# A mixture-of-experts layer and a stencil: the border row between an image's halves, by 32-partition products on the tile itself or by transfers into a border tile

**Trace summary.** The page is one execution under the profiler, slowest core; times in us unless marked ns, Lnnn a source line. Parts: engine busy times, 40 slices in busy tenths (PEclk is TensorE's granted clock), DMA queues, the critical chain, the costliest instruction groups (busy, mean ns, idle before and its releaser), DMA issues.

```text
span 356.3 us, 6562 instructions
## 1 busy us (share of the span) xinstructions
PE 304.0 (85%) x1963; PEld 264.1 (74%) x1963; DVE 285.2 (80%) x523; ACT 252.6 (71%) x465; POOL 160.7 (45%) x136
## 2 busy tenths in 40 slices
PE   1759133899999999999999999999999988467886
PEld 0648123899999999999999999999999978122334
DVE  4896773598899889988888988998898893299991
ACT  1688213796997899699699979969978870188421
POOL 2566306144345445543533554554354413287650
PEclk9999655899999999999999999999999999699999
DMA  7904355886677787766867886776784500596832
GB/s 270 379 7 127 110 225 168 312 265 218 213 256 264 269 278 254 263 198 244 281 205 261 266 294 208 247 242 224 229 266 152 158 3 30 171 300 118 179 103 77
DMA packets 49860, 74.27 MB, mean 208 GB/s; under 512 B 3349, under 2 KB 40751, under 8 KB 49712
## 3 DMA queue, kind: packets, MB, share of 16 engines
q1 hardware_dynamic: 45104, 62.29, 53.5%
q0 software_dynamic: 4368, 11.54, 10.6%
q10 hardware_dynamic: 368, 0.20, 0.2%
HBM read 63.51 MB, written 9.31 MB: 204 GB/s over the span
## 4 chain that ended last, share of the span: by engine, by line
PE 72%; DVE 13%; DMA 6%; ACT 3%; issue 3%; POOL 1%; SPq 1%; DVEq 0%; POOLq 0%; ACTq 0%
PE psum L1005 24%; PE psum L1032 19%; PE psum L1034 10%; PE psum L998 5%; PE psum L974 2%; PE psum L1000 2%; PE psum L1027 2%; DMA t_y<-y_rows 2%; PE psum L1069 1%; DMA x_sb<-t_y 1%; PE psum L913 1%; PE psum L924 1%; DMA x_sb<-in_x_dram 1%; PE psum L1068 1%; DVE t_d1b2f L1540 1%
## 5 line engine op out<-in xcount | busy, mean ns | idle before, releaser
L798 POOL DMA_INDIRECT gathered<-h_rows,src_cur x40 | 64.9, 1622 | 123.1 <-DVE src_cur L1336 103.3
L1032 PE MATMUL psum<-w_split,hid 128*128 128x512 f32 x296 | 106.7, 403 | 1.4 <-DVE y_sb L1388 1.4
L1005 PE MATMUL psum<-slot_h,w_split 128*128 128x256 f32 x768 | 97.4, 287 | 2.3 <-DVE slot_h L1353 1.5
L1005 PEld LDWEIGHTS psum<-slot_h,w_split 128*128 128x128 f32 x768 | 95.4, 195 | 3.5 <-issue 2.9
L1034 PE MATMUL psum<-w_split,hid 128*128 128x256 f32 x296 | 82.8, 280 | 0.0
L1347 DVE TENSOR_TENSOR w_split<-raw_b,w_split 128x2048 fp32r<-128x2048 f32 x23 | 52.7, 2292 | 19.6 <-ACT w_split L622 19.6
L1032 PEld LDWEIGHTS psum<-w_split,hid 128*128 128x128 f32 x296 | 55.6, 188 | 14.1 <-issue 1.7
L654 ACT ACTIVATE hid<-relu 128x512 fp32r<-128x512 f32 (+1 forms) x92 | 51.0, 590 | 16.4 <-DVE relu L1359 16.4
L811 POOL DMA_INDIRECT y_rows<-y_sb,dst_cur x39 | 48.7, 1249 | 28.6 <-issue 11.6
L645 ACT ACTIVATE relu<-psum,b_cur 128x256 f32<-128x256 f32 x128 | 53.6, 490 | 10.8 <-PE psum L1005 9.0
L1341 DVE TENSOR_TENSOR w_split<-raw_a,w_split 128x2048 fp32r<-128x2048 f32 x23 | 52.6, 2285 | 8.8 <-DMA gathered<-h_rows,src_cur 5.9
(11 more groups left out here) (184 smaller groups left out, 395.3 us busy)
## 6 DMA issues: line engine op xcount, KB each, us to landing
raw_a<-in_L_cond_exp_w_dram SPq DMA_DIRECT2D x23, 1024.0 KB, 6.2
raw_b<-in_L_cond_exp_w_dram SPq DMA_DIRECT2D x23, 1024.0 KB, 5.6
t_y<-y_rows SPq DMA_DIRECT2D x6, 512.0 KB, 8.4
x_sb<-in_x_dram SPq DMA_DIRECT2D x4, 512.0 KB, 6.7
h_rows<-h_tok SPq DMA_DIRECT2D x16, 128.0 KB, 2.2
x_sb<-t_y POOLq DMA_DIRECT2D x4, 512.0 KB, 4.8
out_dram<-t_out SPq DMA_DIRECT2D x3, 512.0 KB, 3.0
b_all<-in_L_cond_exp_b_dram SPq DMA_DIRECT2D x1, 1024.0 KB, 10.4
```

Source lines behind the costliest of these rows:

```text
L798: pool.indirect_dma_start(out=gathered[:, par, t, :], out_offset=None, in_=h_rows, in_offset=bass.IndirectOffsetOnAxis(ap=src_cur[:, par, ...
L1005: last = pe.matmul(banks[bank][:, ST * (blk % 2):ST * (blk % 2) + rows], w_split[:, 0, par, w, at:at + P], slot_h[:, par, h, k, 0:rows], s ...
L1032: pe.matmul(out.rearrange("p (w d) -> p w d", w=2), hid[:, par, 0, blk, P * t:P * t + P], w_split[:, 1, par, :, D * blk:D * blk + D], star ...
```

**Timings so far.**

- Median of 3 runs: 357.35 us (357.21 to 358.29)
- The profiled execution: span: 356.3 us
- PE, DVE, ACT, POOL busy: 304.0, 285.2, 252.6, 160.7 us
- Granted clock of PE, 318 to 353 us: 1.00
- PE busy, 335 to 344 us: 8.10 of 9 us
- DVE busy, 335 to 344 us: 8.91 of 9 us
- PE busy, 344 to 353 us: 8.94 of 9 us

**Reference program.**

```python
# x: (8, 256, 256); first a layer norm, a style network and a top-2 mixture of 8 experts,
# x = x + y; then, on each image of 256 x 256:
Af = A_grid[None] * f[:, None]
Bf = B_grid[None] * f[:, None]
gradv_Af = _grad(Af[:, 0], 1) + _grad(Af[:, 1], 2)
gradvv_Bf = _grad2(Bf[:, 0], 1) + _grad2(Bf[:, 1], 2) + _grad(_grad(Bf[:, 2], 2), 1) + _grad(_grad(Bf[:, 2], 1), 2)
df = -gradv_Af + gradvv_Bf * 0.5
return jnp.maximum(f + df * dt[:, None, None], 0.0)
```

**Patch.** The border row is no longer fetched. The other half's tile is multiplied where it lies, by a product over the 32 partitions that hold the row (0 to 31, or 96 to 127) and the same rows of the 128x128 block; the last pair does this too, in place of the whole block. NEXT, its clearing, its transfers and its constants (256 of the columns of cst) go. The order of the last pair's products in U1 goes from half by half to both own blocks, then both others.

```diff
-            def rows_next(g):
-                ...
-                for n, (u, ready) in enumerate(((U2, t_u2), (U1, t_u1))):
-                    sp.wait_ge(ready, g + 1)
-                    for q, row in ((0, 0), (1, P - 1)):
-                        sp.dma_start(NEXT[par][2 * q + n:2 * q + n + 1, :].rearrange("p (i d) -> p i d", i=2),
-                                     ...).then_inc(next_in[par], 16)
-            rows_next(0)
             for g in range(LAST):
-                if g + 1 < LAST:
-                    rows_next(g + 1)
                 sp.wait_ge(t_relu, g + 1)
...
-            for par in range(2):
-                pool.memset(NEXT[par][:, :], 0.0).then_inc(next_clear, 1)
...
-            def rows_mm(g, q, w, v, k, i=None):
+            def rows_mm(g, q, at, rows, v, k, i=None):
                 v = v.rearrange("p (i q d) -> p q i d", i=2, q=2)
                 out = banks[2 * (g % 2) + q].rearrange("p (i d) -> p i d", i=2)
+                w = cst[rows, at:at + P]
                 if i is not None:
-                    return pe.matmul(out[:, i, :], w, v[:, k, i, :], start=False, stop=False, ...)
-                return pe.matmul(out, w, v[:, k, :, :], start=False, stop=False, ...)
+                    return pe.matmul(out[:, i, :], w, v[rows, k, i, :], start=False, stop=False, ...)
+                return pe.matmul(out, w, v[rows, k, :, :], start=False, stop=False, ...)
-            def own_rows(g, col, u):
-            def all_rows(g, col, u, i=None):
-            def next_rows(g):
+            EVERY = slice(0, P)
+            BORDER = (slice(0, 32), slice(P - 32, P))
+            def own_rows(g, col, u, i=None):
+                for q in range(2):
+                    rows_mm(g, q, col + T * q + P * q, EVERY, u[g % 2], q, i)
+            def other_rows(g, col, u, i=None):
+                return [rows_mm(g, q, col + T * (1 - q) + P * q, BORDER[q], u[g % 2], 1 - q, i) for q in range(2)]
...
             for g in range(NPAIR):
-                if g >= 1:
-                    next_rows(g - 1)
                 pe.wait_ge(t_seed, g + 1)
...
-                (own_rows if g < LAST else all_rows)(g, C_D2, U2)
+                own_rows(g, C_D2, U2)
+                other_rows(g, C_D2, U2)
...
                 if g < LAST:
                     pe.wait_ge(t_u1, g + 1)
                     own_rows(g, C_D1, U1)
+                    other_rows(g, C_D1, U1)[-1].then_inc(t_mm, 1)
             for i in range(2):
                 pe.wait_ge(t_u1, NPAIR + i)
-                all_rows(LAST, C_D1, U1, i)
+                own_rows(LAST, C_D1, U1, i)
+                for last in other_rows(LAST, C_D1, U1, i):
+                    if i == 1:
+                        last.then_inc(t_mm, 1)
```

More of the change, by code:

```diff
@@ L43 @@
 C_EDGE = C_D2 + KD * T
-C_NEXT = C_EDGE + 24
-C_ALL = C_NEXT + KD * P
+C_ALL = C_EDGE + 24
 def width(s):
@@ L95, in constants @@
     d1, d2 = stencil(T)
[L96 to L99, removed]
     c[:, C_D1:C_D1 + KD * T] = d1.T.reshape(KD, P, T).transpose(1, 0, 2).reshape(P, -1)
@@ L293, in moe_then_stencil @@
                 for n in ("t_keep", "t_kept", "t_a0f", "t_b2f", "t_d1b2f", "t_u1", "t_b0f", "t_pf", "t_out"))
-            NEXT = [own(f"t_next_{par}", [P, 2 * D]) for par in range(2)]
             FD = [psum[:, 4 + 2 * par:6 + 2 * par, :].rearrange("p b n -> p (b n)") for par in range(2)]
@@ L356, in moe_then_stencil @@
         t_open, t_seed = sem("t_open"), sem("t_seed")
-        next_clear = sem("next_clear")
-        next_in = [sem(f"next_in{par}") for par in range(2)]
         y1_added = {g: sem(f"y1_added{g}") for g in range(2, NB // 2)}
@@ L492, in _ @@
                                  y_rows_tok[c, :, 4 * g:4 * g + 4, :]).then_inc(y_in[c][g], 16)
-            def rows_next(g):
[L495 to L499, removed]
-                for n, (u, ready) in enumerate(((U2, t_u2), (U1, t_u1))):
-                    sp.wait_ge(ready, g + 1)
-                    for q, row in ((0, 0), (1, P - 1)):
-                        sp.dma_start(NEXT[par][2 * q + n:2 * q + n + 1, :].rearrange("p (i d) -> p i d", i=2),
-                                     u[par][row:row + 1, :].rearrange("p (i q d) -> p i q d", i=2, q=KD)[:, :, 1 - q, :]
-                                     ).then_inc(next_in[par], 16)
-            rows_next(0)
             for g in range(LAST):
-                if g + 1 < LAST:
-                    rows_next(g + 1)
                 sp.wait_ge(t_relu, g + 1)
@@ L1062, in _ @@
                 last.then_inc(t_open, 1)
-            def rows_mm(g, q, w, v, k, i=None):
+            def rows_mm(g, q, at, rows, v, k, i=None):
                 v = v.rearrange("p (i q d) -> p q i d", i=2, q=2)
                 out = banks[2 * (g % 2) + q].rearrange("p (i d) -> p i d", i=2)
+                w = cst[rows, at:at + P]
                 if i is not None:
-                    return pe.matmul(out[:, i, :], w, v[:, k, i, :], start=False, stop=False, skip_group_check=True)
-                return pe.matmul(out, w, v[:, k, :, :], start=False, stop=False, skip_group_check=True)
@@ L1071, in own_rows @@
-            def own_rows(g, col, u):
-                for q in range(2):
-                    at = col + T * q + P * q
-                    rows_mm(g, q, cst[:, at:at + P], u[g % 2], q)
-            def all_rows(g, col, u, i=None):
[L1077 to L1082, removed]
@@ L1084, in next_rows @@
-            def next_rows(g):
[L1085 to L1089, removed]
+                    return pe.matmul(out[:, i, :], w, v[rows, k, i, :], start=False, stop=False, skip_group_check=True)
@@ new lines, in rows_mm @@
+                return pe.matmul(out, w, v[rows, k, :, :], start=False, stop=False, skip_group_check=True)
+            EVERY = slice(0, P)
+            BORDER = (slice(0, 32), slice(P - 32, P))
+            def own_rows(g, col, u, i=None):
+                for q in range(2):
+                    rows_mm(g, q, col + T * q + P * q, EVERY, u[g % 2], q, i)
+            def other_rows(g, col, u, i=None):
+                return [rows_mm(g, q, col + T * (1 - q) + P * q, BORDER[q], u[g % 2], 1 - q, i) for q in range(2)]
@@ L1091, in added @@
             def added(g, v):
                 for q in range(2):
-                    rows_mm(g, q, ident, v[g % 2], q)
+                    rows_mm(g, q, C_IDENT, EVERY, v[g % 2], q)
             for g in range(NPAIR):
-                if g >= 1:
-                    next_rows(g - 1)
                 pe.wait_ge(t_seed, g + 1)
```

**Outcome.** Change in run time: +1.7%.

The change made the kernel slower: 363.28 us against 357.43 us before, a ratio of 1.0174 with a 95% interval of 1.0147 to 1.0201. The profiled executions have spans of 361.5 and 356.3 us.

A forecast was written before the change was run, and what follows sets the result against it. VectorE was taken to set the pace of the stencil's pairs and TensorE the end in the last pair. The terms summed as 357.35 - 0.15 + 0.17, about 357.3 us, range 355.9 to 359.3.

The forecast's parts named there:

- were hidden already: Pairs before the last: removing the small transfers' waits gains little; products with t_next had waited only 0.21 us.
- 0.43 us for every record: TensorE's stencil products: a matmul record costs about 0.43 us whatever its partitions, if only the columns streamed count.
- overlap at opposite ends of the array: Last pair: neighbouring products overlap, saving one record per pair of calls, 0.9 us in all, giving 356.5 us.
- emptying of the array at each change: TensorE's products: going from 128 to 32 partitions and back empties the array, at 0.17 us per change.
- the slow case of 359.6 us: With 0.17 us per partition change, a pair costs 9.3 us and TensorE bounds from the first pair: 357.35 + 2.2 us.
- the prediction's 0.17 us: Assumed cost per change between 128 and 32 partitions on TensorE: a lone record of 0.60 us less 0.43.
- the later release of the first half: Last pair's end: first half released 0.43 us before the second ends, not 0.86; ScalarE's results queue, about 0.2 us later.
- VectorE still set the pace: Stencil pairs before the last: VectorE's period of 8.74 us bounds; TensorE's 20 records, 8.6 us, still fit.
- held the last pair's first product up by 0.2 us at most: Last pair: U2 is written only at 343.95 us, so without transfers its products start 0.1 to 0.2 us earlier at most.

**Why the prediction was wrong.**

**The main cause of the measured time: the last pair's field came late, because the two transfers that complete it were disturbed, by a store that the change let go earlier and by a fetch of instructions.** The kernel went from 357.43 to 363.28 us. With the wait for the next pair's U1 put back ahead of the stores, and all 32-partition products kept, it took 358.66 us beside 357.76 us: of the 1.7% only 0.2% was left. In that run both disturbances were gone, as the fetch, too, had moved, to the last packets of the second transfer. In the traces the two adding transfers took 5.9 and 6.4 us to land instead of 4.9 and 4.8, and ScalarE began on the last field 13.0 us after the first was issued, not 10.4.

**The step that failed was to count the removed waits only where TensorE met them.** The prediction said that the transfers' waits "were hidden already". For the products that was right: TensorE waited for border rows in each of pairs 0 to 2 (0.47, 0.65 and 0.21 us), but VectorE set the pace. But the same waits stood ahead of the stores in SyncE's queue and kept them out of the way of GpSimd's adding transfers. Without them the first store was issued at 329.10 us rather than 332.94, 0.12 us ahead of an adding transfer. The kernel before, with its stores moved ahead of the transfers of U1's border rows, lost 1.8 us, and the adding transfer beside the store took 6.0 us instead of 4.9.

The Trainium skill, DMA: Bandwidth & Descriptors, section Queues, rings and completion order, says that each transfer engine goes round its queues packet by packet; the section Why a DMA increments its semaphore by 16 and not by 1 says that only the full count, with all the engines of the transfer, means that its data has landed. The traces fit both: a store of 512 KB beside an adding transfer of 512 KB made the latter 1.0 to 1.1 us later, and in the changed kernel everybody waited for the last five packets of the second adding transfer, after 340.4 us.

**A second part was not thought of at all: a fetch of instructions.** TensorE's list of instructions is longer with the change (1975 matmul records against 1963), so that a block's end falls earlier in the work. A block of 16 KB that was fetched after 344 us before was fetched between 338 and 341 us, in the second adding transfer. With pair 1's store held back, so that nothing but the fetch ran beside that transfer, it still took 5.8 us instead of 4.8. With 88 more instructions on TensorE the fetch came 7 us earlier, and the long landing moved with it: 7.3 us for the first transfer, 5.1 for the second. How the 2.6 us divide is thereby known roughly: about 1.0 us for pair 0's store, 1.0 us for the fetch, and 0.6 us more where pair 1's store came on top of the fetch. The fetch was not taken away singly in the total time, as the kernel meant to move it lost 3.17 us elsewhere. Nor does the list alone say when a block is fetched: with the same products, it came at 338.5 us in the changed kernel, at 336.2 us with pair 1's store held and at 339.3 us with both stores held.

The Trainium skill, Runtime: NRT & Kernel Launch, section Instruction fetch mechanics, says that an engine's instructions are refilled in blocks of 16 KiB over a DMA queue of the sequencer's own, and that the cost is mostly hidden. The block and its queue are seen here; the cost was not hidden, but fell on a data transfer, 1.0 us of it.

**The delay then cost a second time, in the clock.** TensorE stood idle for 3.07 us ahead of the last pair, and the granted clock from 347.4 to 351.0 us was 0.54, that is mostly 1.2 GHz and not 2.4; eight records took 4.66 us. With four records of no use put into the gap they took 3.01 us at a granted clock of 1.00, and the kernel 360.95 us. The prediction put the clock at no cost; the trace before had 1.00 from 318 to 353 us.

**That a 32-partition product costs as much as one over 128 partitions was too simple.** The prediction counted 0.43 us for every record, and named two things that no row showed: overlap at opposite ends of the array (faster) and emptying of the array at each change (slower). Both exist. Two own and two other calls in a row, eight records, start 2.94 us before the next group (336.23 to 339.17 us), against 3.46 us for eight records over 128 partitions (344.15 to 347.61 us). So in this order the overlap outweighs the changes, and TensorE never became the bound; the slow case of 359.6 us by that route did not come about. With the last U1 products in the order half by half, stores held, 16 records took 4.98 us instead of 3.35: there the changes win. Over 128 partitions they had taken 3.62 us; 1.36 us more for seven changes is about 0.19 us each, near the prediction's 0.17 us.

The Trainium skill, TensorEngine Tiling (Array Packing), section Key Properties, says both: tiles of the array work independently, and a change of tiling mode drains the engine. The traces fit each half: eight records in 2.94 us instead of 3.46 in the one order, 16 in 4.98 us instead of 3.62 in the other.

**The end of the kernel was rightly seen and too small.** The prediction gave 0.2 us to the later release of the first half, 0.43 us ahead of the second by its count. In the trace ScalarE's first result starts at 357.25 us, 0.03 us behind the last product's end, where before it started 0.82 us ahead of that end. From the last product's end to the end of the span it grew from 3.36 to 4.28 us, 0.9 us: ScalarE's two results follow each other (1.08 us instead of two of 0.60 us with the first hidden), and then the two last stores run together, where the first used to be under way already. With stores held this stretch took 4.43 us, 1.07 us more than before, and the last pair's products gave back 0.67 us. That is most of why that kernel is 0.2% slower than before, not faster. With the old order of the last products as well, the stretch fell to 3.68 us.

**What held:** VectorE still set the pace through pairs 0 to 2. From one U1 to the next it took 8.6 us for pair 1, as before. For pair 2 it took 9.2 us instead of 8.7, because one of its operations took 1.68 us instead of 1.21, beside an addition of GpSimd's that came late behind the first adding transfer:

```profile
336.29 2.65 POOL L840 TENSOR_TENSOR t_pf<-t_pf,t_kept 128x1024 f32<-128x1024 f32 x1
338.35 1.68 DVE L1509 TENSOR_TENSOR t_d1b2f<-t_b2f 128x1016 f32<-128x1016 f32 x1
```

That cost nothing there, as VectorE then waited 2.19 us for the field. And the border transfers themselves held the last pair's first product up by 0.2 us at most (344.15 us, with U2 written at 343.95).

What stays open: the 0.7 us by which the changed kernel's profiled run is late ahead of the disturbed transfers. With the same stores and four more records on TensorE that stretch began 1.7 us earlier, so a single trace can't assign it. It is also open how much of the total each disturbance costs by itself.

**What to carry to other kernels.**

Before taking a wait or a small transfer out of a queue, list what stands behind it in that queue: what goes earlier now, and which transfer on the critical path it will run beside. In this case the waits for the small transfers cost next to nothing, and the stores that they had held back cost 1.8 us when let go early in the old kernel. Keep 32-partition products of opposite ends side by side and in one block, as each change to and from 128 partitions costs; and at the end of a kernel count from the last product to the last store, since releasing two halves together cost 0.9 us.

**What the runs showed of the hardware.**

- A fetch of one 16 KB block of TensorE's instructions, in the midst of a 512 KB transfer, delays its landing by about 1.0 us with no other traffic (5.8 against 4.8 us): a few packets of the transfer come after all others, as if one of the 16 engines had been held. With the stores held the fetch started beside the transfer's last packets only, and it landed in 5.1 us. Where the fetch falls depends in part on how many instructions TensorE has behind it; 88 more moved it by some 7 us.
- A lower clock behind a gap cost 1.6 us on top of the gap: after 3.07 us without work (changed kernel) and after 2.43 us (pair 1's store held) TensorE needed 4.66 and 4.59 us for eight records that take 3.01 us with the stores held, where it had idled 1.21 us before them. With the 88 instructions added, a gap of 1.44 us was followed by 4.66 us (granted clock 0.63), and a later one of 1.31 us by 3.01 us.
- Pairs of 32-partition products at opposite ends of the array overlap in part: four such records occupy 1.2 us, the changes included (2.94 less four times 0.43), where four over 128 partitions occupy 1.7 us.
- One of VectorE's operations, the difference t_d1b2f of two parts of t_b2f, takes 1.21 us where GpSimd is idle, and ends about 1.1 us after GpSimd's addition where it starts before that addition is done. It took 1.68 us in the changed kernel (GpSimd done at 338.94 us, VectorE at 340.03) and 2.49 us with the 88 instructions (340.80 and 341.88 us). The two operations ahead of it, which ran beside the same addition, kept their 1.21 us. In this way a late transfer slowed VectorE through GpSimd.
